# A macaron block on one core: token-major y sums, a tail by batches, held-back expert weights, and part of B·dt·x made from diagonals

## Chip, cores and metric

One core of a Trainium2 chip runs the whole program. The metric is the device time of one execution in microseconds (us), lower is better; the kernel before has a median of 459.05 us over 3 runs (457.26 to 459.73).

## What is computed

The input is x, 2 batches of 1024 tokens with 128 features, all fp32. The reference chains three residual blocks:

```python
x = x + 0.5 * ffn(_layernorm(x), router_w, router_b, w1, w2)
x = x + mamba(_layernorm(x), ...)
x = x + 0.5 * ffn(_layernorm(x), router_w, router_b, w1, w2)
```

`ffn` routes each token to one of 8 experts (argmax of softmax logits), applies `silu(a) * g @ w2[e]` with `a, g = split(x @ w1[e])`, and scales by the top probability. `mamba` is a selective state space layer with 256 inner channels and 16 states:

```python
xc, z = split(x @ W_in);  xc = silu(causal_conv4(xc))
dt_r, Bm, Cm = split(xc @ W_x);  dt = softplus(dt_r @ W_dt + b_dt)
h = exp(dt[..., None] * A) * h + (dt * x_t)[..., None] * B_t[:, None, :]   # for every token, in order
y_t = sum over s of h[..., s] * C_t[s]
out = _layernorm(((y + xc * D_skip) * silu(z)) @ W_out)
```

## The kernel before, in words

Tokens lie in 16 tiles of 128 (NT), two batches of 8 tiles (TB), chunks of 512 tokens (CH). Channels lie in two halves of 128 (NH). There are three blocks of code, each with a hand-written order on every engine, and semaphores between the engines; a block begins when all engines have left the one before.

**The expert layer** (`ffn_sems` L218 to `ffn_tensor` L562, run twice). Tokens are normalised and scored, then sorted by expert into 23 slots of 128 rows. SyncE stores the rows to HBM (`store_rows`, L344); GpSimd gathers one slot at a time (`gather`, L364), 8 slots ahead, and scatters results (`scatter`, L370). ScalarE normalises a slot (L534), TensorE turns it (L622), VectorE copies the expert's w1 into a ring of 3 (`pick`, L479), TensorE makes both hidden halves (L634) and the output (L646), VectorE gates (L488) and adds (L497). TensorE runs spare matmuls in waits (`keep_warm`, L327). In the first run SyncE loads the experts' w1 and w2 (L675, L676), with the row store ahead of expert 5 (`SPLIT`), then the other weights (L688); VectorE and TensorE wait for all of the experts' weights (L503, L614).

**The projections** (L1084 to L1321): layer norm, W_in, convolution, W_x, W_dt and softplus by chunks. z is made channel-major.

**The recurrence** is a loop over 64 units (batch b, state s, half h, in this order; a pair is both halves of one state), each over 1024 tokens:
- ScalarE scales 8 tiles of dtx (tokens on partitions) by B's column for a pair (`scale`, L928), and makes exp(dt·A) for each unit (`decay`, L938).
- TensorE turns the 8 scaled tiles back into PSUM (`inject`, L983). Two such buffers exist (`SLOTS`).
- VectorE runs the scan (L876) into a ring of 4 (`H_RING`).
- GpSimd multiplies by C, which SyncE broadcasts from HBM (L775), into a ring of 3 (L789).
- TensorE adds this to y with two 512-column matmuls against the identity (`add`, L998). y is channel-major in 4 PSUM banks.

TensorE's order in unit k is inject(k+2), add(k-1). Work for batch 1 is put between units of batch 0: VectorE at k = 5, 17 (L882), 9, 21 (L889), 13, 25 (L813), and at k = 16 and 26 (`LATE_TURN`) TensorE turns a chunk of dtx in the buffer that the scan has just left (L855), ScalarE copies it out (`hold_turned`, L830), and only then inject(k+2) can follow. GpSimd adds ln_b to the rows behind units 38 and 46 (L796).

**The tail.** The last product runs on VectorE (L901). Then VectorE adds the skip term (L864) and gates (L868); TensorE projects with W_out (L1016), ScalarE copies rows out (L946), and all 16 tiles are normalised together (L258 to L298), scaled (L759) and added (L764), GpSimd taking the last 4 tiles. When the odd tiles are normalised, TensorE runs 16 spare matmuls (L1052), and the block ends when all engines are through.

Of the kernel before, what the change touches and what calls it, by code (L numbers as in the profile page):

```python
# [13 lines left out]
P = 128  # L14
EPS = 1e-5
GROUP = 4


def macaron_kernel(nc, x_in, W_in, conv_w, conv_b, W_x, W_dt, b_dt, A_log, D_skip, W_out, ln_g, ln_b,
# [27 lines left out]
    SPLIT = 5  # L47
# [5 lines left out]
    with ExitStack() as ctx:  # L53
# [10 lines left out]
        x_rows = nc.dram_tensor("x_rows", (N, D), F32).ap()  # L64

# [85 lines left out]
        TB = L // P  # L151
        assert (C_RING + HC_RING + CPB) * L == E * 2 * F and CPB == B == NH == 2
# [33 lines left out]
        H, dA, scaled = carve((P, H_RING, L), (P, DECAY_RING, L), (P, SCALED_RING * TB, NH * P))  # L186
# [6 lines left out]
        silu_z = sb("silu_z", [P, NH, N])  # L193
# [11 lines left out]
        loaded_w = sem("loaded_w")  # L205
# [12 lines left out]
        def ffn_sems(tag, n):  # L218
            xs_before = [16 * n * len(range(k, SLOT_TILES, XS_RING)) for k in range(XS_RING)]
            f = {n: sem(f"{tag}_{n}") for n in (  # L220
                "var_ready", "std_ready", "shift_ready", "xT_psum", "xT_ready", "router_psum", "router_ready", "logits_psum", "sub_ready",
# [5 lines left out]
            f["ys_stored"] = [sem(f"{tag}_ys_stored{k}") for k in range(YS_RING)]  # L227
            return f

        xs_loaded = [sem(f"xs_loaded{k}") for k in range(XS_RING)]  # L230
        x_back = [sem(f"x_back{g}") for g in range(NG)]
        FF = [ffn_sems("ffn0", 0), ffn_sems("ffn1", 1)]
        M = {n: sem(f"m_{n}") for n in (
            "A_exp", "neg_A_ready", "pads_clear", "xc_psum", "z_psum", "xc_pre_ready", "silu_z_ready",
            "conv_step", "xc_ready", "proj_psum", "relu_act", "relu_dve", "dtxT_dve", "skip_added", "hC_last", "late_added", "v_psum", "soft_abs_ready", "soft_exp_ready",
            "soft_ln_ready", "round_ready", "err_ready", "log_ready", "dve_err_ready", "dve_log_ready", "dt_ready",
            "dtx_ready", "bc_ready", "x_plus_b", "dtxT_psum", "dtxT_ready", "B_cols_psum", "B_cols_ready",
            "scaled_ready", "dBx_psum", "dA_ready", "scan_done", "hC_ready", "summed", "yz_ready", "o_psum",
            "o_ready", "w1_again")}
        M["c_stored"] = [sem(f"m_c_stored{b}") for b in range(B)]  # L240
# [99 lines left out]
        def wait_scattered(sp, f):  # L340
            for k in range(YS_RING):
                sp.wait_ge(f["ys_stored"][k], 16 * ((SLOT_TILES - 1 - k) // YS_RING + 1))
# [39 lines left out]
        def ffn_vector(dve, f, arrives, w1_signal, w1_count):  # L382
# [280 lines left out]
        with nc.Block() as block:  # L663
            @block.sync
            def _(sp):
# [701 lines left out]
```

## Time and profile before

| | value |
|---|---|
| median of 3 runs | 459.05 us |
| the profiled execution, its own time | 460.79 us |
| its span, first to last instruction | 458.9 us |
| mean granted TensorE clock | 0.936 of full |
| busy: TensorE / VectorE / ScalarE / GpSimd | 89% / 72% / 62% / 57% |
| DMA | 38.98 MB, mean 85 GB/s |

The span is shorter than the execution's own time by 1.9 us, which lie outside the first and last instruction. Busy shares are means over three blocks with different limits, so they don't say what bounds the time. PE is TensorE's matmuls, PEld its weight loads, DVE VectorE, ACT ScalarE, POOL GpSimd, SP SyncE. An fp32 matmul shows as two records, a transpose as one. Matmul durations include the pipeline's latency; the pitch of a series is what counts.

### The profile page before, as it was taken

Reading aid. Unit: us, or ns where it says so; the run is one execution under the profiler, and the core shown is the slowest. Engines: PE = TensorE matmul, PEld = TensorE weight load, DVE = VectorE, ACT = ScalarE, POOL = GpSimd, SP = SyncE. Lnnn points to the kernel's source line nnn. Section 1 sums busy time; section 2 is a strip of 40 time slices with the busy share of each in tenths; the row PEclk is TensorE's granted clock in tenths of the full one; section 3 lists DMA queues with packets and bytes.
Section 4 is the critical chain, followed back from the end, with each engine's and each line's share of the span. In section 5 each row is a group of like instructions: output and inputs, shape, how many; then the busy total and the mean of one; then the engine's idle time right before and its main releaser. Section 6 shows DMA issues by size and latency. Waiting matters only on the chain. (4 is left out here: it accounts for less than half of the span.)

```text
span 458.9 us, 7517 instructions
## 1 busy us (share of the span) xinstructions
PE 410.0 (89%) x2516; PEld 316.7 (69%) x2516; DVE 329.2 (72%) x492; ACT 286.3 (62%) x546; POOL 263.5 (57%) x188
## 2 busy tenths in 40 slices
PE   7848999994999799995998999999994896999994
PEld 7848999994533555554555566665654886999994
DVE  3734666643997989893996998888887784666652
ACT  3204444421879999997999999999905222444440
POOL 3043666532010299993896999999940205577633
PEclk9776999997999999997999999999998678999998
DMA  7992111103000312222122232322208031221100
GB/s 215 313 278 47 42 49 51 39 24 110 1 4 21 126 46 93 91 97 88 46 94 91 95 112 86 123 92 95 89 13 354 1 96 29 45 52 48 48 25 29
DMA packets 25158, 38.98 MB, mean 85 GB/s; under 512 B 4449, under 2 KB 17314, under 8 KB 25122
## 3 DMA queue, kind: packets, MB, share of 16 engines
q1 hardware_dynamic: 22178, 32.38, 21.5%
q0 software_dynamic: 2944, 6.13, 5.4%
q8 instruction: 21, 0.34, 0.3%
q14 instruction: 15, 0.12, 0.1%
HBM read 33.19 MB, written 5.31 MB: 84 GB/s over the span
## 5 line engine op out<-in xcount | busy, mean ns | idle before, releaser
L789 POOL TENSOR_TENSOR w_sb<-phase,w_sb 128x1024 f32<-128x1024 f32 x63 | 153.5, 2482 | 17.0 <-DVE phase L876 16.4
L876 DVE TENSOR_TENSOR_SCAN phase<-phase,psum 128x1024 f32<-128x1024 f32 x64 | 144.2, 2278 | 25.7 <-PE psum L983 21.8
L998 PE MATMUL psum<-w_sb,ident 128*128 128x512 f32 x256 | 120.9, 597 | 0.0
L928 ACT ACTIVATE phase<-dtxT,B_cols 128x256 f32<-128x256 f32 x256 | 105.4, 493 | 4.8 <-PE psum L983 4.3
L634 PE MATMUL psum<-phase 128*128 128x128 f32 x736 | 93.8, 283 | 0.0
L983 PEld LDWEIGHTS psum<-ident,phase 128*128 128x128 f32 x512 | 61.4, 143 | 44.6 <-issue 18.5
L634 PEld LDWEIGHTS psum<-phase 128*128 128x128 f32 x736 | 90.0, 200 | 0.1
L983 PE MATMUL psum<-ident,phase 128*128 128x128 f32 x512 | 71.3, 280 | 8.7 <-ACT dtxT L830 6.5
L364 POOL DMA_INDIRECT phase<-token_rows,token_row x46 | 45.3, 984 | 57.6 <-DMA token_rows<-x_tok 22.7
L938 ACT ACTIVATE phase<-dt,neg_A 128x1024 f32<-128x1024 f32 x64 | 69.9, 1134 | 0.0
L998 PEld LDWEIGHTS psum<-w_sb,ident 128*128 128x128 f32 x256 | 44.7, 194 | 32.8 <-issue 32.5
L548 ACT ACTIVATE phase<-psum 128x512 f32<-128x512 f32 x46 | 27.5, 598 | 51.7 <-PE psum L634 51.7
L330 PE MATMUL psum<-ident 128*128 128x128 f32 x232 | 40.7, 352 | 15.8 <-ACT xn_tok L298 7.2
L488 DVE TENSOR_TENSOR phase<-phase,psum 128x512 f32<-128x512 f32 x46 | 31.7, 688 | 30.4 <-PE psum L634 30.4
L330 PEld LDWEIGHTS psum<-ident 128*128 128x128 f32 x232 | 38.7, 262 | 17.1 <-ACT xn_tok L298 7.4
L479 DVE COPY phase<-w_sb 128x1024 f32 x46 | 31.9, 694 | 24.6 <-issue 23.3
L646 PE MATMUL psum<-w_sb,phase 128*128 x368 | 48.1, 275 | 0.0
L646 PEld LDWEIGHTS psum<-w_sb,phase 128*128 128x128 f32 x368 | 44.4, 192 | 0.1
L534 ACT ACTIVATE phase<-phase 128x128 f32<-128x128 f32 x46 | 22.8, 495 | 29.2 <-DMA phase<-token_rows,token_row 29.2
L370 POOL DMA_INDIRECT x_rows<-phase,token_row x23 | 22.6, 981 | 25.4 <-DVE phase L497 24.8
L370 POOL DMA_INDIRECT out<-phase,token_row x23 | 22.9, 995 | 20.9 <-DVE phase L497 20.3
L497 DVE SCALAR_TENSOR_TENSOR phase<-psum,phase 128x128 f32<-128x128 f32 x46 | 16.1, 351 | 12.7 <-PE psum L646 12.2
(170 smaller groups left out, 336.5 us busy)
## 6 DMA issues: line engine op xcount, KB each, us to landing
w_sb<-c_rows SPq DMA_DIRECT2D x32, 512.0 KB, 3.5
w_sb<-ffn_w SPq DMA_DIRECT2D x16, 512.0 KB, 7.2
token_rows<-x_tok SPq DMA_DIRECT2D x8, 264.0 KB, 4.6
w_sb<-ffn_w SPq DMA_DIRECT2D x8, 256.0 KB, 7.5
x_tok<-attn_x SPq DMA_DIRECT2D x4, 256.0 KB, 4.2
x_tok<-x_rows SPq DMA_DIRECT2D x4, 256.0 KB, 3.9
phase<-token_rows,token_row POOLq DMA_INDIRECT x46, 2.8
x_rows<-phase,token_row POOLq DMA_INDIRECT x23, 2.7
```

The source lines that it names most:

```text
L330: nc.tensor.matmul(psum[:, bank, 0:P], ident[:], ident[:], start=True, stop=True)
L364: nc.gpsimd.indirect_dma_start(xs_sb[:, t % XS_RING, :], None, token_rows, bass.IndirectOffsetOnAxis(ap=token_row[:, t:t + 1], axis=0)).th ...
L370: nc.gpsimd.indirect_dma_start(into, bass.IndirectOffsetOnAxis(ap=token_row[:, t:t + 1], axis=0), ys_sb[:, t % YS_RING, :], None).then_inc ...
L479: nc.vector.tensor_copy(w1_tile[:, t % W1_RING, :], w1_sb[:, ds(e * (2 * F), 2 * F)]).then_inc(f["w1_ready"], 1)
L634: last = nc.tensor.matmul(psum[:, 2 * k + part, c * P:(c + 1) * P], w1_tile[:, t % W1_RING, part * F + c * P:part * F + (c + 1) * P], xsT_ ...
L646: last = nc.tensor.matmul(ys_bank(t), u_sb[:, t % U_RING, c * P:(c + 1) * P], w2_sb[:, ds(e * (FC * D) + c * D, D)], start=(c == 0), stop= ...
L789: nc.gpsimd.tensor_tensor(hC[:, k % HC_RING, :], H[:, k % H_RING, :], C_sb[:, j % C_RING, :], ALU.mult).then_inc(M["hC_ready"], 1)
L876: nc.vector.tensor_tensor_scan(H[:, k % H_RING, :], dA[:, k % DECAY_RING, :], dBx_bank[k % SLOTS], 0.0, ALU.mult, ALU.add).then_inc(M["sca ...
L928: nc.scalar.activation(scaled[:, (j % SCALED_RING) * TB + t, :], dtxT[:, tile, :], ACT.Copy, scale=B_cols[:, tile, s:s + 1]).then_inc(M["s ...
L938: nc.scalar.activation(dA[:, k % DECAY_RING, :], dt[:, h, batch[b]], ACT.Exp, scale=neg_A[:, h * S + s:h * S + s + 1]).then_inc(M["dA_read ...
L983: last = nc.tensor.transpose(dBx_bank[k % SLOTS][:, t * P:(t + 1) * P], scaled[:, (j % SCALED_RING) * TB + t, h * P:(h + 1) * P], ident[:])
L998: mm = nc.tensor.matmul(psum[:, Y_AT + 2 * h + q, :], ident[:], hC[:, k % HC_RING, q * CH:(q + 1) * CH], start=b > 0 and s == 0, stop=s == ...
```

## The change

- **Expert weights** 5 to 7 of the first expert layer are issued only when slot 2 has been gathered; SyncE itself waits for the weights and counts experts as landed; `pick` waits for its expert by that count, and the waits for all weights go. The spare matmuls ahead of the slots are 24 where they were 12, in both expert layers.
- **Zeroed scratch.** GpSimd zeroes 128 x 2048 of `dt`, and SyncE copies it four times (4 MB in all) into a new HBM tensor `B_diag` during the first expert layer.
- **Diagonals.** SyncE stores B's columns for the last two tiles of each batch, element by element, on the diagonals of 128 x 128 matrices in `B_diag` (3 states early, the other 13 and the 16 of batch 1 ahead of pair 3), and loads two such matrices (128 KB) for each pair, ahead of C's load. ScalarE scales 6 tiles a pair; TensorE makes the other 2 of a unit by a matmul of dtx's tile with the diagonal.
- **Token-major y.** `add` is 8 transposes of the product that accumulate in PSUM. The skip term of both batches is 16 small matmuls a batch, behind units 8 to 22. z is made token-major; the gate is one product for 4 tiles; its result is turned before W_out.
- **Order.** ScalarE copies the late dtx out ahead of the decay; the ln_b additions go behind the loop.
- **Tail by batches.** Batch 0 is normalised, scaled and added before batch 1's statistics; GpSimd takes 2 tiles.

```diff
@@ first block, SyncE
-                    if e == SPLIT:
+                    if e == EARLY_EXPERTS:
                         store_rows(sp, FF[0])
...
+                        sp.wait_ge(loaded_w[0], 32 * EARLY_EXPERTS)
+                        sp.sem_inc(experts_landed, EARLY_EXPERTS)
+                        sp.wait_ge(xs_loaded[2], 16)
...
+                sp.wait_ge(loaded_w[1], 32 * (E - EARLY_EXPERTS))
+                sp.sem_inc(experts_landed, E - EARLY_EXPERTS)
...
+                sp.wait_ge(M["zeros_ready"], 1)
+                for b in range(B):
+                    for half in range(2):
+                        states = slice(half * S // 2, (half + 1) * S // 2)
+                        sp.dma_start(B_diag[b, states].rearrange("s j (p n) -> (s j p) n", p=P).rearrange(
+                            "(p r) n -> p (r n)", p=P), dt[:, 0, :]).then_inc(M["diag_clear"], 16)
@@ ffn_vector, pick / ffn_tensor
+                if arrives:
+                    dve.wait_ge(experts_landed, e + 1)
...
-            keep_warm(12, 0)
-            pe.wait_ge(loaded_w, 16 * 2 * E)
+            keep_warm(24, 0)
@@ recurrence_sync
+            def store_diagonals(b, states):
+
+                sp.wait_ge(M["B_cols_ready"], b + 1)
+                for t in range(DIAG_TILES):
+                    sp.dma_start(diagonal(b, states, t), B_cols[:, b * TB + ACT_TILES + t, states],
+                                 allow_slow_non_contiguous=True).then_inc(M["diag_stored"][b], 16)
+
+            def load_diagonals(j):
+
+                b, s = PAIRS[j]
+                stores = 1 if b or s < EARLY_STATES else 2
+                sp.wait_ge(M["diag_stored"][b], 16 * DIAG_TILES * stores)
+                if j == 2:
+                    sp.wait_ge(M["dtxT_psum"], CPB)
+                if j >= DIAG_RING:
+                    sp.wait_ge(M["dBx_psum"], NH * (j - DIAG_RING + 1))
+                sp.dma_start(diag[j % DIAG_RING], B_diag[b, s].rearrange("j (p n) -> p j n", p=P)
+                             ).then_inc(M["diag_loaded"][j % DIAG_RING], 16)
+
+            store_C(0)
+            sp.wait_ge(M["diag_clear"], 16 * 2 * B)
+            store_diagonals(0, slice(0, EARLY_STATES))
+            store_C(1)
             for j, (b, s) in enumerate(PAIRS):
+                if j == EARLY_STATES:
+                    store_diagonals(0, slice(EARLY_STATES, S))
+                    store_diagonals(1, slice(0, S))
+                load_diagonals(j)
@@ recurrence_tensor: inject, add, skip
+                for t in range(DIAG_TILES):
+                    at = ACT_TILES + t
+                    last = nc.tensor.matmul(dBx_bank[k % SLOTS][:, at * P:(at + 1) * P],
+                                            dtxT[:, b * TB + at, h * P:(h + 1) * P], diag[j % DIAG_RING][:, t, :],
+                                            start=True, stop=True)
...
-                for q in range(CPB):
-                    mm = nc.tensor.matmul(psum[:, Y_AT + 2 * h + q, :], ident[:],
-                                          hC[:, k % HC_RING, q * CH:(q + 1) * CH], start=b > 0 and s == 0,
-                                          stop=s == S - 1)
+                for t in range(TB):
+                    mm = nc.tensor.matmul(y_at(t, h), hC[:, k % HC_RING, t * P:(t + 1) * P], ident[:], is_transpose=True,
+                                          start=not s and not h and t % 2 == 0, stop=k % KB == KB - 1 and t % 2 == 1)
...
+                if k == K - 1:
+                    turn_yz(0)
+                    turn_yz(1)
                 if k >= 1:
                     add(k - 1)
+                    if (k - 1) % KB in SKIP_BEHIND:
+                        skip((k - 1) // KB, SKIP_BEHIND.index((k - 1) % KB))
...
             add(K - 1)
-            for b in range(B):
-                project(b)
+            project(0)
+            turn_yz(2)
+            project(1)
+            turn_yz(3)
+            project(2)
+            project(3)
@@ recurrence_vector, tail
-                dve.wait_ge(M["summed"], KB * (b + 1) - NH + h + 1)
...
+                dve.wait_ge(M["summed"], KB * (b + 1))
+                rows = silu_z[:, g * GROUP:(g + 1) * GROUP, :].rearrange("p j m -> p (j m)")
+                nc.vector.tensor_tensor(rows, y_bank[q], rows, ALU.mult).then_inc(M["yz_ready"], 1)
...
+            norm_variance(dve, norm, y_row, written, batch_tiles[0])
+            norm_rstd(dve, norm, batch_tiles[0], 1)
+            finish(0, batch_tiles[0])
+            norm_variance(dve, norm, y_row, written, batch_tiles[1])
+            norm_rstd(dve, norm, batch_tiles[1], 2)
+            chain(dve, finish(1, slice(HALF, POOL_TILES.start)))
@@ recurrence_scalar
             for j in range(1, len(PAIRS)):
-                decay(NH * j)
                 if NH * j - DECAY_RING in LATE_TURN:
                     late = LATE_TURN.index(NH * j - DECAY_RING)
                     hold_turned(CPB + late, dBx_bank[LATE_TURN[late] % SLOTS])
+                decay(NH * j)
...
+            hold_yzT(0)
+            hold_yzT(1)
+            rows_out(0)
+            hold_yzT(2)
+            rows_out(1)
+            hold_yzT(3)
+            rows_out(2)
+            finish(0)
+            rows_out(3)
+            finish(1)
```

`finish` on VectorE normalises the batch's even tiles, waits for the odd ones, scales all of the batch's tiles by ln_g and adds them to x; on ScalarE it takes the deviation and normalises the odd tiles.

## Rows read from the trace of the kernel before

**Rows 1.** Window of the loop: us, busy (records) PE, PEld, DVE, ACT, POOL; clock, DMA, GB/s

```profile
159.20:342.40 183.20, 176.10 (x786) 105.77 (x785) 156.80 (x75) 168.16 (x315) 161.55 (x67) 0.98 0.24 84
```

**Rows 2.** Groups by line, the scan: busy us, mean ns, idle before it

```profile
L876 DVE TENSOR_TENSOR_SCAN phase<-phase,psum 128x1024 f32<-128x1024 f32 x64 | 144.2, 2278 | 25.7 <-PE psum L983 21.8 <-issue 2.7 <-ACT phase L938 1.1
```

**Rows 3.** Timeline of the loop: start, us, engine, line, count

```profile
203.82 3.29 ACT L928 ACTIVATE phase<-dtxT,B_cols 128x256 f32<-128x256 f32 x8
209.09 3.28 ACT L928 ACTIVATE phase<-dtxT,B_cols 128x256 f32<-128x256 f32 x8
...
305.97 1.04 PE L983 MATMUL psum<-ident,phase 128*128 128x128 f32 x8
306.84 1.88 PE L998 MATMUL psum<-w_sb,ident 128*128 128x512 f32 x4
308.56 1.04 PE L983 MATMUL psum<-ident,phase 128*128 128x128 f32 x8
```

**Rows 4.** Timeline, GpSimd and VectorE in the loop

```profile
157.79 5.05 POOL L1080 TENSOR_TENSOR dtxT<-w_sb,dtxT 128x1024 f32<-128x1024 f32 x2 [23.24 <-DVE dtxT L809]
162.78 9.37 POOL L789 TENSOR_TENSOR w_sb<-phase,w_sb 128x1024 f32<-128x1024 f32 x4
226.41 13.66 POOL L789 TENSOR_TENSOR w_sb<-phase,w_sb 128x1024 f32<-128x1024 f32 x5 [0.23 <-DVE phase L876]
...
216.37 4.46 DVE L876 TENSOR_TENSOR_SCAN phase<-phase,psum 128x1024 f32<-128x1024 f32 x2 [7.53 <-PE psum L983]
```

**Rows 5.** Timeline, start of the slots: first expert layer, then second

```profile
26.88 0.17 DVE L469 TENSOR_TENSOR token_row<-all_row,again_row 128x7 uint32<-128x7 f32 x1
28.17 1.18 POOL L364 DMA_INDIRECT phase<-token_rows,token_row  x1 [22.66 <-DMA token_rows<-x_tok]
36.49 3.76 PE L634 MATMUL psum<-phase 128*128 128x128 f32 x16
...
379.56 2.92 PE L330 MATMUL psum<-ident 128*128 128x128 f32 x24
381.88 1.02 POOL L364 DMA_INDIRECT phase<-token_rows,token_row  x1 [21.52 <-DVE token_row L469]
386.65 3.59 PE L634 MATMUL psum<-phase 128*128 128x128 f32 x16
```

**Rows 6.** Windows, columns as in rows 1: starts of slots, a stretch of transposes

```profile
36.50:41.80 5.30, 5.30 (x26) 5.30 (x26) 2.66 (x4) 1.91 (x5) 2.78 (x3) 0.50 0.28 60
386.70:390.00 3.30, 3.30 (x17) 3.30 (x17) 0.00 (x0) 1.35 (x3) 2.39 (x4) 0.50 0.20 41
...
154.60:157.90 3.30, 1.79 (x13) 1.43 (x13) 3.25 (x5) 2.88 (x7) 0.10 (x1) 1.00 0.00 0
```

**Rows 7.** DMA: loads in 33.2 to 36.2, row store in 373.5 to 378.5; C's loads

```profile
q1 hardware_dynamic: 1270, 0.15, 36.8%
...
q1 hardware_dynamic: 2112, 1.08, 87.2%
...
w_sb<-c_rows SPq DMA_DIRECT2D x32, 512.0 KB, 3.5
```

**Rows 8.** Timeline of the tail

```profile
342.04 1.22 DVE L868 TENSOR_TENSOR silu_z<-psum,silu_z 128x1024 f32<-128x1024 f32 x1
342.23 7.38 PE L1016 MATMUL psum<-W_out_sb,silu_z 128*128 128x128 f32 x64
349.65 0.59 ACT L946 COPY xnT<-psum 128x512 f32<-128x512 f32 x1 [1.20 <-PE psum L1016]
353.61 3.19 ACT L298 ACTIVATE xn_tok<-xnT,x_tok 128x128 f32<-128x128 f32 x8 [1.18 <-DVE x_tok L280]
355.66 1.89 DVE L759 TENSOR_TENSOR xn_tok<-xn_tok,ln_g_sb 128x512 f32<-128x512 f32 x3
356.85 6.63 PE L330 MATMUL psum<-ident 128*128 128x128 f32 x32 [7.24 <-ACT xn_tok L298]
357.59 3.92 DVE L764 TENSOR_TENSOR x_tok<-x_tok,xn_tok 128x512 f32<-128x512 f32 x3
```

More of the change, by code:

```diff
@@ L764, in add_rows, with diagonal, store_C @@
+        def add_rows(engine, tiles):
+            rows = x_tok[:, tiles, 0:D]
+            normed = xn_tok[:, tiles.start * D:tiles.stop * D].rearrange("p (j d) -> p j d", d=D)
             return engine.tensor_tensor(rows, rows, normed, ALU.add)
+        EARLY_STATES = 3
+        def diagonal(b, states, t):
+            first = B_diag[b, states.start, t, 0:1]
+            return bass.AP(first.tensor, first.offset, [[P + 1, P], [2 * P * P, states.stop - states.start], [1, 1]])
         def recurrence_sync(sp):
-            for c in range(NC):
-                sp.wait_ge(M["bc_ready"], c + 1)
-                sp.dma_start(c_rows[:, chunk[c]], proj_sb[R + S:BC, c, :]).then_inc(M["c_stored"][c // CPB], 16)
+            def store_C(b):
+                for c in range(b * CPB, (b + 1) * CPB):
+                    sp.wait_ge(M["bc_ready"], c + 1)
+                    sp.dma_start(c_rows[:, chunk[c]], proj_sb[R + S:BC, c, :]).then_inc(M["c_stored"][b], 16)
+            def store_diagonals(b, states):
[17 more added lines that the diff above has]
+            store_C(1)
@@ L957, in recurrence_scalar @@
             act.wait_ge(M["dtxT_dve"], 1)
-            scale(0, range(GROUP, TB))
+            scale(0, range(GROUP, ACT_TILES))
             decay(1)
@@ L978, in inject @@
                 j, h = divmod(k, NH)
+                b = PAIRS[j][0]
                 if k >= SLOTS:
                     pe.wait_ge(M["scan_done"], k - SLOTS + 1)
-                for t in tiles:
-                    pe.wait_ge(M["scaled_ready"], TB * j + t + 1)
-                    last = nc.tensor.transpose(dBx_bank[k % SLOTS][:, t * P:(t + 1) * P],
-                                               scaled[:, (j % SCALED_RING) * TB + t, h * P:(h + 1) * P], ident[:])
-                if tiles.stop == TB:
-                    last.then_inc(M["dBx_psum"], 1)
+                for t in range(ACT_TILES):
+                    pe.wait_ge(M["scaled_ready"], ACT_TILES * j + t + 1)
+                    nc.tensor.transpose(dBx_bank[k % SLOTS][:, t * P:(t + 1) * P],
+                                        scaled[j % SCALED_RING][:, t, h * P:(h + 1) * P], ident[:])
@@ L988, in add, with y_at @@
+                last.then_inc(M["dBx_psum"], 1)
+            def y_at(t, h):
+                return psum[:, Y_AT + t // 2, (t % 2) * NH * P + h * P:(t % 2) * NH * P + (h + 1) * P]
             def add(k):
                 b, s, h = UNITS[k]
[L991 to L992 removed]
+                if b and not s and not h:
+                    pe.wait_ge(M["yz_ready"], b * CPB)
                 if k == K - 1:
@@ new lines, in turn_yz @@
+            def turn_yz(g):
+                pe.wait_ge(M["yz_ready"], g + 1)
+                if g < CPB:
+                    pe.wait_ge(M["scan_done"], K - SLOTS + 1)
+                if g % CPB:
+                    pe.wait_ge(M["yzT_ready"], g)
+                for j in range(GROUP):
+                    for h in range(NH):
+                        at = (j * NH + h) * P
+                        last = nc.tensor.transpose(yzT_bank[g][:, at:at + P], silu_z[:, g * GROUP + j, h * P:(h + 1) * P],
+                                                   ident[:])
+                last.then_inc(M["yzT_psum"], 1)
@@ L1017, in project @@
+            def project(c):
+                pe.wait_ge(M["yzT_ready"], c + 1)
+                if not c:
+                    pe.wait_ge(M["scan_done"], K)
+                for j in range(GROUP):
+                    rows = slice(c * CH + j * P, c * CH + (j + 1) * P)
+                    for h in range(NH):
+                        mm = nc.tensor.matmul(o_bank[c][:, j * D:(j + 1) * D], yzT[:, h, rows], W_out_sb[:, h, :],
                                               start=(h == 0), stop=(h == NH - 1))
-                    mm.then_inc(M["o_psum"], 1)
+                mm.then_inc(M["o_psum"], 1)
```

224 lines of the change are left out of this document (119 added, 105 removed).

## The prediction

> **What bounds the kernel now.** I read the windows by stage first, then the groups by line of the longest stage, then its timeline. The loop takes 183.2 of 458.9 us, with TensorE busy for 176.1 and ScalarE for 168.2 of them at nearly full clock [rows 1]. The scan, through which every unit passes, waited 25.7 us, 21.8 of them for `inject` [rows 2]: the bound is in front of VectorE. In batch 1 `inject` returns every 2.59 us (305.97 to 308.56): 0.87 for 8 transposes (0.109 each) and 1.72 for the 4 records of `add` (0.43 each), with no gap [rows 3]. ScalarE is as tight: a pair takes 5.27 us (203.82 to 209.09), 2.64 a unit, 3.29 of the pair being 8 scalings, 0.41 each [rows 3]. Back to back the scan's pitch is 2.18 (4.46 less one of 2.28) [rows 2, 4], and GpSimd's 2.33 (9.37 less 2.38, by 3) [rows 4]. At 2.59 a unit batch 1 takes 83 us, so batch 0 took 100: there ScalarE is behind, and where dtx is turned late the scan stood still for 7.5 us [rows 4].
>
> **The loop.** TensorE's unit becomes 14 transposes (6 in `inject`, 8 in `add`) and 2 fp32 matmuls of 128 columns. The second kind is 4 records at 0.115, the pitch of W_out's 64 records in 7.38 [rows 8]. 14 x 0.109 + 4 x 0.115 = 1.99 us; the skip term adds 0.46 behind 16 of 64 units, 2.1 on the mean. Accumulating transposes don't occur in the trace; their price lies between a transpose's 0.109 and a matmul's two records, 0.23, and I take the transpose, since the operation is the same but for the accumulation; at the upper end a unit would be 2.96. ScalarE loses 2 of 8 scalings, 0.82 a pair: 4.45, or 2.22 a unit. So TensorE and ScalarE fall below VectorE (2.18) and GpSimd (2.33), and **GpSimd's product becomes the bound**. Beside an inserted VectorE operation it takes 3.33 (13.66 for five is 3 x 2.33 and 2 x 3.33) [rows 4]; there are six such. Its first unit starts at 162.8 in both kernels, behind its own two subtractions [rows 4]. 162.8 + 63 x 2.33 + 6 x 1.0 = 315.6. At the change of batch both gates must be through before add(32), and the scan for unit 35 comes 1.1 late: 316.7. The late turns of dtx: `hold_turned` goes ahead of a decay (1.0) and behind 6 scalings, not 8 (0.8), and the scan runs up to three units (7 us) ahead of GpSimd, so this hole is covered; without that lead it would show again. Behind product 61 (314.4) TensorE now has add(61) 0.9, a turn 0.9, its copy 1.0, a turn 1.0, and two adds of 0.9: the last sum is there at 320.0 and not at 342.4 [rows 8]. **Loop: -22.4.**
>
> **The diagonals.** Loads of 128 KB a pair run beside C's of 512 KB, which land in 3.5 us [rows 7], at a DMA share of 0.24 [rows 1]: covered; they stand ahead of C on SyncE, and GpSimd waits for C, but both are asked for two pairs early. The stores are the unknown. Ahead of pair 3 there are 2 x 128 x (13 + 16) = 7424 elements of 4 bytes, 464 for each of 16 engines, on the queue that then has to bring diagonal 3 and C for pair 3. The small loads took 0.368 x 3.0 us x 16 / 1270 packets = 14 ns each, the row store to HBM (528 bytes a packet) 0.872 x 5.0 x 16 / 2112 = 33 ns [rows 7]. SyncE reaches these stores at about 156.8, when the second chunk of dtx is turned (in 154.6 to 157.9 [rows 6]). Product 6 is due at 162.8 + 6 x 2.33 + 1.0 = 177.8. Before it come a scan of 2.3, an `inject` of 1.1, the load (at most C's 3.5) and the stores' own landing (an estimate of 1.8, half of C's): 8.7 in all, so 12.3 us are free. 464 x 14 is 6.5, no stall; 464 x 33 is 15.3, a stall of 3.0. I take the second, as it is the row of a store to HBM. **Diagonals: +3.0** (0 to much more, see the rivals).
> The Trainium skill's "DMA: Bandwidth & Descriptors", section Specifications, says that below 512 B a DMA engine does a read-modify-write, so a 4-byte store should not be cheaper than a large one; by the load row the result would be 435.6 us, by the store row, which this rule favours, 438.6. No row here has a 4-byte store.
>
> **First expert layer.** Token numbers are ready at 27.05, but the first gather starts at 28.17, behind the row store, whose packets share the queue with the last three experts; the first hidden matmul is at 36.49 [rows 5]. The second layer has no such load: gather 381.88, matmul 386.65, 4.8 later [rows 5]. So 27.1 + 4.8 = 31.9: -4.6. Then 26 records ran in 5.3 us at half clock [rows 6]; at 0.115 they take 3.0, and with 24 spare matmuls where there were 12 the engine has worked until just before. Of these 2.3 I take 1.7, as ScalarE's and VectorE's steps don't shrink. **-6.3**, bounds -3 (the clock stays low) and -7. The held weights are needed only behind the slots of five experts. Zeroing 4 MB, GpSimd's memset, and the later weights lie beside slots with a DMA share of 0.2 to 0.3 [rows 6]: nothing, since gathers run 8 slots ahead; without this lead a slowed gather would show at once. z's matmuls stream as many columns as before, the copies are as large: nothing, between -0.5 and +0.5.
>
> **The tail**, from the last sum on. W_out for 4 tiles: 1.84; turn 0.9; again 1.84; copy out 0.59 [rows 8]: batch 0's rows at +5.3. From the end of the last copy (350.24) to the first normalisation (353.61) it took 3.4 [rows 8], here 4.3, as ScalarE first copies turned and projected rows: +9.6. ScalarE's 4 tiles 1.6 (3.19 by 8), VectorE's scale 8 x 0.158 and add 8 x 0.327 (1.89 and 3.92 by 12): +15.1. Only then batch 1's statistics, 4.3 with four tiles more: +19.4; 4 tiles 1.6: +21.0; then the 32 spare records, 6.6 at low clock [rows 8]: +27.7. VectorE's own rest (6 x 0.485) ends at +23.9. Before, the same point was 363.5 - 342.4 = 21.1. **Tail: +6.6**, bounds +4 and +8. What was one pass is now two in a row on VectorE, and only W_out overlaps. The w1 load follows the last sum as before and is hidden by the tail and the routing.
>
> **Second expert layer.** The 12 spare matmuls more run from 382.5 to about 385.4 (2.92 for 24 records [rows 5]) in what was a gap, after which 17 records ran at half clock in 3.3 us [rows 6]; at 0.115 they take 2.0. **-1.3**, bounds -1.4 and +0.5 (they delay the first turn).
>
> **Sum.** -22.4 + 3.0 - 6.3 + 6.6 - 1.3 = -20.4. The profiled execution of 460.79 (span 458.9 and 1.9 around it) becomes 440.4; it is 1.7 above the median of the runs, 459.05, which becomes **438.6**.
>
> **Rivals.**
> *The stores of the diagonals stop the loop.* The stall is 464 x p - 12.3 us, p the time of one store on one engine. All else gives -23.4, so the change is worth nothing at p = 77 ns and slower by over 0.5% from 82 ns; at 100 ns it is +10.7, 469.7. For: no row shows such a store, and they are scattered over 4 MB. Against: the two prices seen are 14 and 33. Chance 0.05 beyond 77 ns, 0.08 between 40 and 77 (442 to 459).
> *Transposes don't keep the clock up.* TensorE would run 18 records of twice 0.11 in a unit, 3.96 us; 64 units are 253, not 183: +70, with the other terms 528. Against: from 154.6 to 157.9 it ran nothing but 13 transposes, and the granted clock stayed at 1.00, the 2.4 GHz level [rows 6]. Chance 0.02.
> The Trainium skill's "TensorE: Matmul & The Clock Gate", section Part 4: PE-mode transpose, says that transposes do not count as activity in the same way and don't engage the full rate; by that rule the loop runs at 1.2 GHz. The stretch above speaks against it.
> *Batch 0 keeps its pace*, since its holes come from the order and not from ScalarE's load: only batch 1 gains, 32 x (2.59 - 2.33) = 8.3. -8.3 - 6.3 + 6.6 - 1.3 = -9.3: 449.8. For: four engines now wait for one another within a lead of 3 to 4 units. Chance 0.12.
> *The tail costs nothing*: 432.0. Chance 0.07.
> *The held weights do nothing*, because the row store was late by itself: 444.9. Chance 0.06.
>
> **Numbers.** My forecast proper has 0.60, 434 to 444. The range of 430 to 452 takes in the tail's rival, the weights', batch 0's and part of the stores'. Runs of this kernel differ by up to 0.5%, so about that can be told from no change: faster 0.92, same 0.01 (p near 77 ns), slower 0.07.
>
> **What would show it.** GpSimd's product back to back at a pitch of 2.33 with few gaps, and the scan waiting for it and not for `inject`; `inject` and `add` within 2.1 us a unit; ScalarE idle by about 0.1 a unit; the first hidden matmul near 32; the diagonals' stores done by about 163; the last sum some 26 us earlier in the trace; 28 us from it to the end of the spare matmuls. Wrong would be: TensorE's clock at 0.5 in the loop, products waiting for C or for scan 6 by over 10 us, or VectorE through with the tail at +15.

## The result, and the profile after

The changed kernel takes **445.12 us** (median of 9 runs, 443.95 to 447.40) against 458.64 for the kernel before (10 runs): ratio 0.971, 95% interval 0.969 to 0.974, so 13.5 us faster. In two later comparisons it had 0.968 and 0.973. The forecast was 438.6. Two further executions, the profiled one at 445.29 (span 443.5) and one at 448.17, are not in the median.

The time goes as follows, in us of the two traces. The first line is GpSimd's first product (L859, before L789), the second from there to the last sum on TensorE, the third from there to the first statistics of the second expert layer.

| Part | before | after | difference | forecast |
|---|---|---|---|---|
| up to the first product | 162.8 | 155.75 | -7.0 | -6.3 |
| first product to last sum | 179.6 | 167.2 | -12.4 | -22.4 + 3.0 |
| tail | 21.4 | 26.3 | +4.9 | +6.6 |
| second expert layer | 95.1 | 94.3 | -0.8 | -1.3 |

The groups by line over the loop come first, as [rows 2] had them for before.

```profile
core 0 of [0], span 443.5 us
L859 POOL TENSOR_TENSOR w_sb<-phase,w_sb 128x1024 f32<-128x1024 f32 x63 | 152.2, 2468 | 8.2 <-DVE phase L939 7.1 <-issue 0.4
L939 DVE TENSOR_TENSOR_SCAN phase<-phase,psum 128x1024 f32<-128x1024 f32 x63 | 139.5, 2268 | 4.8 <-PE psum L1085 4.2 <-issue 0.3
L1001 ACT ACTIVATE phase<-dtxT,B_cols 128x256 f32<-128x256 f32 x180 | 75.0, 497 | 6.0 <-PE psum L1085 5.7
L1011 ACT ACTIVATE phase<-dt,neg_A 128x1024 f32<-128x1024 f32 x61 | 67.0, 1140 | 3.8 <-DVE phase L939 3.7
L1103 PE MATMUL psum<-ident,w_sb 128*128 128x128 f32 x496 | 66.5, 278 | 6.5 <-DVE silu_z L932 3.3 <-POOL w_sb L859 1.8
```

The scan waited 25.7 us before over its 64 units [rows 2] and 5.4 now; 4.8 of that lie in the window of these rows, which has 63 of them. The first line's 8.2 us of idle time for 160.4 us says that GpSimd is the bound, as forecast. The windows of the slots' start (26 to 42), of the loop and of the tail, with columns as in [rows 1], show TensorE's clock:

```profile
core 0: us, PE busy (x) PEld busy (x) DVE busy (x) ACT busy (x) POOL busy (x), PEclk, DMA share, GB/s
26.00:42.00 16.00, 13.22 (x111) 12.26 (x110) 7.81 (x12) 6.88 (x17) 10.89 (x11) 1.00 0.67 189
155.70:323.00 167.30, 145.95 (x1220) 137.48 (x1221) 161.15 (x72) 143.69 (x248) 156.88 (x66) 0.98 0.40 115
323.00:349.30 26.30, 16.17 (x113) 15.81 (x112) 16.17 (x53) 7.86 (x16) 2.80 (x2) 0.74 0.41 160
```

In the loop TensorE runs transposes and few matmuls, and was granted 0.98: the 2.4 GHz level held. Most of the time missing against the forecast lies at two places where VectorE has an operation that reads and writes SBUF alone. The first is behind scan 5; the timeline of VectorE, then of GpSimd, from 163 to 176:

```profile
start us, us, engine line op out<-in xcount [idle before <-releaser]
160.93 4.46 DVE L939 TENSOR_TENSOR_SCAN phase<-phase,psum 128x1024 f32<-128x1024 f32 x2 [0.29 <-issue]
165.31 5.55 DVE L945 TENSOR_TENSOR xn_tok<-xn_tok,dtxT 128x1024 f32<-128x1024 f32 x1
170.78 4.45 DVE L939 TENSOR_TENSOR_SCAN phase<-phase,psum 128x1024 f32<-128x1024 f32 x2
```
```profile
162.75 7.02 POOL L859 TENSOR_TENSOR w_sb<-phase,w_sb 128x1024 f32<-128x1024 f32 x3
173.18 4.69 POOL L859 TENSOR_TENSOR w_sb<-phase,w_sb 128x1024 f32<-128x1024 f32 x2 [3.41 <-DVE phase L939]
```

The addition behind scan 5 (L945, a rounding correction to the logarithm from which batch 1's dt is made; `LATE_LOG` in the code) took 5.55 us; alone such an addition takes 1.2. Three products of GpSimd end at 169.77, 1.1 us before the addition does (170.86), and then GpSimd idles 3.41 us for scan 6, which stands behind the addition. The same at the loop's end, VectorE and then GpSimd:

```profile
306.80 6.93 DVE L939 TENSOR_TENSOR_SCAN phase<-phase,psum 128x1024 f32<-128x1024 f32 x3
313.77 8.04 DVE L964 TENSOR_TENSOR w_sb<-phase,w_sb 128x1024 f32<-128x1024 f32 x1
```
```profile
306.73 9.39 POOL L859 TENSOR_TENSOR w_sb<-phase,w_sb 128x1024 f32<-128x1024 f32 x4
316.02 4.71 POOL L863 TENSOR_TENSOR x_tok<-x_tok,ln_b_sb 128x1024 f32<-128x1024 f32 x2
```

VectorE's product for unit 63 is asked for at 313.77 and ends at 321.81, 1.1 us after GpSimd's product 62 and both `ln_b` additions (320.73). Nobody needs those additions before 336. TensorE stands still for it and then runs W_out slowly, with 0.65 of the clock granted from 322 to 326 (its timeline):

```profile
317.91 1.04 PE L1103 MATMUL psum<-ident,w_sb 128*128 128x128 f32 x8
321.87 1.09 PE L1103 MATMUL psum<-ident,w_sb 128*128 128x128 f32 x8 [2.92 <-DVE w_sb L964]
322.80 3.27 PE L1135 MATMUL psum<-W_out_sb,xc 128*128 128x128 f32 x16
```

The diagonals' stores, on SyncE's queue:

```profile
149.74 6.55 SPq L817 DMA_DIRECT2D B_diag<-B_cols  x4
158.91 0.36 SPq L829 DMA_DIRECT2D phase<-B_diag  x1
```

They begin at 149.7, 6.0 us ahead of the first product, as forecast (156.8 against 162.8). The DMA view from 153 to 158.9, where the queue has little else, counts 5827 packets at a share of 91.9%:

```profile
q1 hardware_dynamic: 5827, 0.04, 91.9%
```

0.919 x 5.9 us x 16 / 5827 is 14.9 ns a packet. The prediction had taken the 33 of the store row [rows 7], with 14 as the other end. Diagonal 3, asked for at 158.91, landed at 164.1, and TensorE used it for unit 6 from 164.50 on without a wait (its timeline):

```profile
164.50 0.61 PE L1085 MATMUL psum<-phase,dtxT 128*128 128x128 f32 x4
```

Scan 6 could start only at 170.78, behind the addition. So the stores delayed nothing here.

### The profile page after: what moved, and what is told of

It is laid out like the page before. It is cut to its first block and busy times, and to the rows that moved or that the text cites. A ratio compares the mean times of both kernels' runs of the same rounds, so it can differ in the third digit from the quotient of the medians.

```text
span 443.5 us, 8657 instructions
## 1 busy us (share of the span) xinstructions
PE 384.7 (87%) x3052; PEld 355.6 (80%) x3052; DVE 336.7 (76%) x499; ACT 266.3 (60%) x487; POOL 266.6 (60%) x189
## 5 line engine op out<-in xcount | busy, mean ns | idle before, releaser
L859 POOL TENSOR_TENSOR w_sb<-phase,w_sb 128x1024 f32<-128x1024 f32 x63 | 152.2, 2468 | 8.2 <-DVE phase L939 7.1
L649 PE MATMUL psum<-phase 128*128 128x128 f32 x736 | 89.6, 275 | 0.0
L1001 ACT ACTIVATE phase<-dtxT,B_cols 128x256 f32<-128x256 f32 x192 | 80.1, 497 | 6.4 <-PE psum L1085 5.7
L1103 PE MATMUL psum<-ident,w_sb 128*128 128x128 f32 x512 | 68.6, 278 | 9.4 <-DVE silu_z L932 3.3
L1103 PEld LDWEIGHTS psum<-ident,w_sb 128*128 128x128 f32 x512 | 58.4, 143 | 13.0 <-POOL w_sb L859 5.6
L1076 PE MATMUL psum<-ident,phase 128*128 128x128 f32 x384 | 55.4, 281 | 12.1 <-DVE phase L939 9.9
L343 PE MATMUL psum<-ident 128*128 128x128 f32 x280 | 45.3, 335 | 18.4 <-ACT xn_tok L311 9.8
L343 PEld LDWEIGHTS psum<-ident 128*128 128x128 f32 x280 | 43.2, 246 | 19.6 <-ACT xn_tok L311 10.0
L1076 PEld LDWEIGHTS psum<-ident,phase 128*128 128x128 f32 x384 | 43.9, 143 | 17.3 <-DVE phase L939 14.0
L503 DVE TENSOR_TENSOR phase<-phase,psum 128x512 f32<-128x512 f32 x46 | 31.6, 688 | 26.8 <-PE psum L649 21.4
L1085 PE MATMUL psum<-phase,dtxT 128*128 128x128 f32 x256 | 40.0, 280 | 0.0
L1085 PEld LDWEIGHTS psum<-phase,dtxT 128*128 128x128 f32 x256 | 34.6, 196 | 0.0
```

The costliest lines, as they stand in the source:

```text
L343: nc.tensor.matmul(psum[:, bank, 0:P], ident[:], ident[:], start=True, stop=True)
L649: last = nc.tensor.matmul(psum[:, 2 * k + part, c * P:(c + 1) * P], w1_tile[:, t % W1_RING, part * F + c * P:part * F + (c + 1) * P], xsT_ ...
L859: nc.gpsimd.tensor_tensor(hC[:, k % HC_RING, :], H[:, k % H_RING, :], C_sb[:, j % C_RING, :], ALU.mult).then_inc(M["hC_ready"], 1)
L1001: nc.scalar.activation(scaled[j % SCALED_RING][:, t, :], dtxT[:, tile, :], ACT.Copy, scale=B_cols[:, tile, s:s + 1]).then_inc(M["scaled_re ...
L1076: nc.tensor.transpose(dBx_bank[k % SLOTS][:, t * P:(t + 1) * P], scaled[j % SCALED_RING][:, t, h * P:(h + 1) * P], ident[:])
L1085: last = nc.tensor.matmul(dBx_bank[k % SLOTS][:, at * P:(at + 1) * P], dtxT[:, b * TB + at, h * P:(h + 1) * P], diag[j % DIAG_RING][:, t, ...
```

## Experiments

**Theory A**: a VectorE operation that goes from SBUF to SBUF can't run beside a GpSimd product, and where GpSimd's next instruction is ready, it loses more than one turn. Rivals: that operation is slow by itself or for transfers (B); its delay is covered (C). **Theory E**: ScalarE would bound the loop without the diagonals. The times of the start differ between executions of one kernel: the first hidden matmul came at 30.17 in one trace of the changed kernel and at 34.11 in another, which had the clock at 0.50 from 10 to 20 us. So the traces are compared from GpSimd's first product on, and a difference of 1 or 2 us in the medians is not read as an effect.

**The changed kernel again.** 

> The changed kernel again, beside the next three kernels. Every theory: ratio to the kernel before 0.971 +- 0.004, last product on VectorE about 8 us, the first late insertion (the addition to log_late behind scan 5) 5 to 6 us.

444.03 us, ratio 0.968 (0.966 to 0.971). Last product 8.05 us, addition behind scan 5 5.57, first product to last sum 167.56.

**e1: the `ln_b` additions behind the last product.**

```diff
+            pool.wait_ge(M["hC_last"], 1)
             for b in range(B):
                 rows = x_tok[:, batch_tiles[b], 0:D]
```


> GpSimd's two ln_b additions wait until VectorE's last product is made. Theory A (VectorE's product of two SBUF operands is held up for as long as GpSimd has a next instruction ready, whatever that is): the last product ends 1.2 us behind GpSimd's product 62, so it takes 3.6 us and not 8.05, the last sum comes 4.5 us earlier, 440.6 us in all. Theory B (that product is slow by itself, or because of transfers or of TensorE's reads): it stays at 8 us, and the time at 445. Theory C (the wait goes, but the additions then hold VectorE's gates or TensorE up): last product 3.6 us, the time lower by less than 2 us.

442.50, 0.966 (0.963 to 0.970). In VectorE's timeline the last product takes 3.42:

```profile
310.65 4.62 DVE L940 TENSOR_TENSOR_SCAN phase<-phase,psum 128x1024 f32<-128x1024 f32 x2
315.30 3.42 DVE L965 TENSOR_TENSOR w_sb<-phase,w_sb 128x1024 f32<-128x1024 f32 x1
```

B falls. From the end of GpSimd's product 62 to the last sum it is 3.7 us, not 6.8 and 7.7 as in the first two traces of the changed kernel; from the last sum to the second layer's first hidden matmul 48.1, not 49.8 and 49.5. So 4.8 to 5.4 us are gone in the trace; the median is only 1.5 lower, with intervals that overlap. The sum gained 3 to 4 and not 4.5, as add(62) and add(63) now stand behind `turn_yz(1)` on TensorE, which waits for ScalarE's copy. By luck the addition behind scan 5 got in a turn earlier here (2.82 us), without any hole; the loop took 162.0.

**e2: product 5 held until the addition is done.**

```diff
+                if k == LATE_LOG[0]:
+                    pool.wait_ge(M["late_added"], 1)
```


> GpSimd's product 5 waits until VectorE's insertion behind scan 5 is done; nothing else changes. Theory A: the insertion takes 3.3 us and not 5.55 (the rest of product 4, then 1.2), scan 6 starts 2.2 us earlier, GpSimd's idle time there falls from 3.4 to about 1.2 us, twice over the loop ends 2 us earlier: 443 us. Theory B: the insertion stays at 5.5 us and GpSimd loses another 2.4 us: 447 us. Theory C (scan 6 waits for something else at that point): insertion 3.3 us, time unchanged at 445.

445.30, 0.969 (0.965 to 0.973). In the trace as A has it:

```profile
169.12 3.23 DVE L947 TENSOR_TENSOR xn_tok<-xn_tok,dtxT 128x1024 f32<-128x1024 f32 x1
172.28 4.45 DVE L941 TENSOR_TENSOR_SCAN phase<-phase,psum 128x1024 f32<-128x1024 f32 x2
```

GpSimd's hole is 1.25 and not 3.41, first product to last sum 165.95, 1.6 less than the changed kernel beside it. The times don't show it (+1.3, the wrong sign): within the starts' differences.

**e3: the stores three times.**

```diff
+                    for extra in range(2):
+                        sp.dma_start(diagonal(b, states, t, extra), B_cols[...],
+                                     allow_slow_non_contiguous=True).then_inc(M["diag_stored"][b], 16)
...
-                sp.wait_ge(M["diag_stored"][b], 16 * DIAG_TILES * stores)
+                sp.wait_ge(M["diag_stored"][b], 16 * DIAG_TILES * 3 * stores)
```


> Each store of diagonals is made three times (twice more into a scratch that nobody reads), and the load of a diagonal waits for all. Theory D (a 4-byte packet takes 13.7 ns, and the stores of the changed kernel end some 10 us before anybody needs them): they end at about 178 us of the trace and not 159, diagonal 3 is there at about 181, and the loop stands still ahead of unit 6 for 10 us: 455 us (452 to 458). Rival (the stores already cost 3 us in the changed kernel, each repeat costs its whole 9.4 us): +19, 464 us. Rival (they are covered by the lead of the rings even three times over): 445 us.

Median 461.06, 1.004 (1.001 to 1.007); the profiled execution 456.65. SyncE's queue in it:

```profile
168.51 3.80 SPq L821 DMA_DIRECT2D B_junk<-B_cols  x2
172.36 2.68 SPq L833 DMA_DIRECT2D phase<-B_diag  x1
```

Counted from the first product (154.34), diagonal 3 is asked for at 18.0, in the changed kernel at 3.2 (158.91 - 155.75): 14.9 later. It landed 7.1 us behind the asking, and TensorE waited for it:

```profile
179.50 1.22 PE L1089 MATMUL psum<-phase,dtxT 128*128 128x128 f32 x4 [16.26 <-DMA phase<-B_diag]
```

GpSimd's hole ahead of product 6 is 14.86 and not 3.41: 11.4 more. So here the stores bind. In the changed kernel diagonal 3 landed at 164.1, and scan 6 started at 170.78; less the 0.61 of the diagonals' matmuls it had some 6 us to spare. Part of this is the hole that the addition made; an estimate without the hole is 169.77 - 2.27 - 0.61 - 164.1 = 2.8 us. In the trace this fits theory D (+13.7 in the span to the run beside it, +10 expected), in the medians (+17) it lies nearer to the second theory; the others took 2 to 5 us more than the profiled one, at a granted clock of 0.925 to 0.929 and not 0.938, and why is open.

**e4: the diagonals alone undone**: eight tiles scaled and transposed, no scratch.

```diff
-        ACT_TILES, DIAG_TILES, DIAG_RING = TB - 2, 2, 4
+        ACT_TILES, DIAG_TILES, DIAG_RING = TB, 0, 4
...
```


> The diagonals alone are undone: ScalarE scales all eight tiles again, TensorE transposes all eight, no scratch, no stores and loads of diagonals; sums, tail and held weights stay as changed. Theory E (with token-major sums alone ScalarE is the bound, at its old pace of 2.64 us a unit, so that most of the loop's gain hangs on the diagonals): from GpSimd's first product to the last sum 176 to 180 us and not 167, 455 us in all. Rival (TensorE alone was the bound before; ScalarE only kept its pace): the loop stays at 167 us, 445 us in all.

451.82, 0.987 (0.982 to 0.991). The loop by line:

```profile
L845 POOL TENSOR_TENSOR w_sb<-phase,w_sb 128x1024 f32<-128x1024 f32 x63 | 153.7, 2467 | 18.8 <-DVE phase L925 11.3 <-issue 6.9
L925 DVE TENSOR_TENSOR_SCAN phase<-phase,psum 128x1024 f32<-128x1024 f32 x63 | 140.0, 2270 | 23.0 <-PE psum L1062 19.2 <-issue 3.3 <-ACT phase L997 0.5
L987 ACT ACTIVATE phase<-dtxT,B_cols 128x256 f32<-128x256 f32 x241 | 99.3, 496 | 4.0 <-PE psum L1062 4.0
```

ScalarE's 241 scalings are back, the scan waits 23.0 us, nearly as before, and first product to last sum is 175.6: 8.4 more than with the diagonals and only 4.0 less than before the change. Theory E holds for the loop, at the lower edge of its 176 to 180; the whole time is 3 us under the 455 expected. Two things stand beside it: the last product took 1.35 us and not 8, asked for 0.27 us before the end of GpSimd's product 62:

```profile
327.09 1.35 DVE L950 TENSOR_TENSOR w_sb<-phase,w_sb 128x1024 f32<-128x1024 f32 x1
```

And the hole behind the late turn at 16, which the forecast wanted covered by the lead, is back in full: 6.7 us ahead of product 18, against 0.3 with the diagonals.

This kernel has no diagonals' matmuls, and from 322 to 330 TensorE ran nothing but transposes, with the full clock granted:

```profile
322.00:330.00 8.00, 6.79 (x61) 6.34 (x60) 5.82 (x3) 4.85 (x5) 7.42 (x4) 1.00 0.00 1
```

**e5: weights not held.**

```diff
-                        sp.wait_ge(loaded_w[0], 32 * EARLY_EXPERTS)
-                        sp.sem_inc(experts_landed, EARLY_EXPERTS)
-                        sp.wait_ge(xs_loaded[2], 16)
...
+                sp.wait_ge(loaded_w[0], 32 * EARLY_EXPERTS)
+                sp.sem_inc(experts_landed, EARLY_EXPERTS)
```


> The last three experts' weights follow the row store at once, as before the change; all else is as changed. Theory F (the held weights brought some 4.9 us less about 1 for the spare matmuls): the first hidden matmul comes some 4 us later, 449 us. Rival (the row store and the gathers are late by themselves, and the gain comes from the warm clock alone): no change, 445 us.

449.62, 0.981 (0.977 to 0.985), against 0.971 for the changed kernel: +4.5 us. From the token numbers (ready at 26.9) to the first product (160.36) it is 133.5 us, in the traces of the changed kernel and of every run here with the same start 129.2 to 131.3: 2.2 to 4.3 more. The loop is as long as in the changed kernel, 167.33. So holding the weights brings about what theory F says. But the first hidden matmul comes 7.1 us behind the token numbers, with held weights 5.2 to 5.7 and before the change 9.4: the holding gives 1.3 to 1.9 us there and the rest later in the layer.

**e6: the last spare matmuls earlier.**

```diff
-            pe.wait_ge(M["out_norm"]["xn_odd"], NT // 2)
+            pe.wait_ge(M["out_norm"]["shift_ready"], 2)
             keep_warm(16, Y_AT)
```


> The 32 spare records at the end of the tail wait for batch 1's shift and not for its last normalised tile, so they start some 2 us earlier. Theory G (these matmuls are what the middle block's end waits for, as VectorE and GpSimd are through 2.6 to 3.2 us ahead of them): the block ends 2 to 2.6 us earlier, 442.8 us. Rival (the next layer then starts at half clock and loses as much): 445 us.

444.49, 0.969 (0.965 to 0.973): no difference that the times can tell. In the trace the last sum is 46.45 us ahead of the second layer's first hidden matmul, in the changed kernel 49.50 to 49.78: -3.1, and the layer's own length stays. Theory G holds in the trace alone.

**e7: a copy in place of the addition**, for chunk 2, so without its rounding correction.

```diff
-                    nc.vector.tensor_tensor(log_late[:, q], log_late[:, q], log_err[:, CPB + q], ALU.add
+                    if q == 0:
+                        step = nc.vector.tensor_copy(log_late[:, q], log_late[:, q])
...
```


> VectorE's insertion behind scan 5, an addition of two SBUF operands, is a plain copy of the same tile (the rounding correction of the logarithm is left out for chunk 2). Theory A (the hold-up comes with two SBUF operands): the copy takes 1.2 us or less wherever GpSimd stands, GpSimd's product beside it is not stretched, its idle time of 3.4 us there shrinks to 0 to 0.5, and the time is 442 us. Rival (any VectorE operation from SBUF to SBUF is held up): 3 to 5.6 us as before, 445 us.

446.61, 0.973 (0.968 to 0.978).

```profile
165.06 5.02 DVE L946 COPY xn_tok<-xn_tok 128x1024 f32<-128x1024 f32 x1
```

Theory A as I had put it falls: the number of operands is not what counts, the copy of one SBUF tile was held up for as long, and GpSimd's hole behind it was still 2.88 us. A copy of this size alone takes less than an addition, 0.69 us in the expert layer (the changed kernel's VectorE):

```profile
26.18 0.69 DVE L494 COPY phase<-w_sb 128x1024 f32 x1 [1.16 <-issue]
```

The 0.53 us between 5.55 and 5.02 are this difference, so the wait was the same. The scans, which read SBUF and PSUM, ran at 2.27 us beside GpSimd throughout.

The Trainium skill, "SBUF — State Buffer", section "SBUF: two separate sides", says that VectorE and GpSimd share one pair of ports as an exclusive lock, and that on VectorE's side both operations with two SBUF inputs and those in a two-port mode need it. By that rule the copy is held up in such a mode; its 5.02 us and the addition's 5.55 agree, and so does the undisturbed scan. How many of GpSimd's instructions such an operation waits for is read from the table behind e8.

**e8: a later request for the last product.** In the traces so far the operations that got in at the next boundary had been asked for 0.66 us or more after GpSimd's product began, those of the changed kernel that lost within 0.25. Was it that? (The expectation says that all lost ones lay within 0.25; the ones of e5 and e6 lost at 0.61 and 0.55.)

```diff
-            dve.wait_ge(M["summed"], K - HC_RING)
+            dve.wait_ge(M["summed"], K - HC_RING + 1)
```


> VectorE's last product waits for one sum more (add(61) and not add(60)), so that it is asked for about 1.2 us behind the start of GpSimd's product 62 and not 0.07 us; the ln_b additions stand where the change put them. Theory H (a VectorE operation is served at the next end of a GpSimd product if it is asked for 0.66 us or more behind that product's start, and loses that turn and the next if it is asked for within 0.25 us, as the insertions of the runs so far had it): it starts later, takes 2.5 us and ends 4.5 us earlier, the last sum comes 4.5 us earlier, 440 us. Rival (GpSimd goes ahead whenever its next instruction has nothing to wait for): the product ends where it did, 7 us long, and the time stays at 444.5.

445.83, 0.972 (0.968 to 0.977).

```profile
315.14 6.72 DVE L964 TENSOR_TENSOR w_sb<-phase,w_sb 128x1024 f32<-128x1024 f32 x1 [1.35 <-PE psum L1103]
```

Asked for 1.44 us into product 62, it still lost to both `ln_b` additions and ended at 321.86, where it had (321.81). Theory H falls. What the runs leave standing is this table, of the operations that were held up:

| Kernel, operation | of GpSimd's product left | GpSimd's next instruction was free to go since | took |
|---|---|---|---|
| changed, behind scan 5 | 2.15 | the same scan's end | 5.55 |
| weights not held (e5), behind scan 5 | 1.81 | the same scan's end | 5.23 |
| spares earlier (e6), behind scan 5 | 1.83 | the same scan's end | 5.22 |
| additions behind (e1), behind scan 5 | 1.74 | the same scan's end | 2.82 |
| changed, behind scans 13, 17, 21, 25 | 0.72 | the same scan's end | 1.80 |
| no diagonals (e4), last product | 0.27 | long ago | 1.35 |
| later request (e8), last product | 1.03 | long ago | 6.72 |
| changed, last product | 2.35 | long ago | 8.05 |
| additions behind (e1), last product | 2.34 | not free (waits) | 3.42 |

The third row's operation in VectorE's timeline of e6, and the fourth's in that of e1:

```profile
165.60 5.22 DVE L945 TENSOR_TENSOR xn_tok<-xn_tok,dtxT 128x1024 f32<-128x1024 f32 x1
```
```profile
169.30 2.83 DVE L946 TENSOR_TENSOR xn_tok<-xn_tok,dtxT 128x1024 f32<-128x1024 f32 x1
```

Where GpSimd's next instruction had long been free, it went ahead with 1.03 us or more of the running one left, and so did the one behind it; with 0.27 left VectorE got in. Where both became free at once, VectorE got in with up to 1.74 us left and lost from 1.81 on. That the time left decides is read from these few traces and not tested by itself; what sets the bounds stays open.

**e9: twelve spare matmuls.**

```diff
-            keep_warm(24, 0)
+            keep_warm(12, 0)
```


> Twelve spare matmuls ahead of the first gather's slot, as before the change, and not 24, in both expert layers. By the terms of the prediction: first layer +1.7, second +1.3, 447.5 us. By what the two traces show: second layer +0.8, and nothing in the first, where the clock was granted anyway: 445.3 us. Rival (fewer spares free the first turn and gain): 443.5 us.

448.30, 0.978 (0.974 to 0.982); the changed kernel beside it 447.17, 0.973 (0.970 to 0.976): the intervals overlap. From the second layer's first hidden matmul to the end it took 71.96, with 24 spares 70.6 to 71.1: the spares bring 0.9 to 1.4 there, and the prediction had 1.3. In the first layer the clock was 0.71 from 30 to 40 us, and 1.00 in the changed kernel. From the token numbers to the first product it took 131.1, in the traces with 24 spares and the same start 129.2 to 131.3: no loss that these traces can tell.

**e10: e1, e2 and e6 together**, with VectorE making products 62 and 63.

```diff
-            for k, (b, s, h) in enumerate(UNITS[:K - 1]):
+            for k, (b, s, h) in enumerate(UNITS[:K - 2]):
...
+            pool.wait_ge(M["hC_last"], 2)
...
+            for k in (K - 2, K - 1):
+                dve.wait_ge(M["summed"], k - HC_RING + 1)
...
+                if k >= K - 2:
+                    pe.wait_ge(M["hC_last"], k - K + 3)
```


> The changed kernel with GpSimd's product 5 behind VectorE's insertion, VectorE making products 62 and 63, the ln_b additions behind them, and the last spare matmuls waiting for the shift alone. By the parts: -1.6 for product 5, -4 for the last product (-1.1 more as GpSimd's product 62 is gone), -2 for the block's end: 436 us, 439 where the parts hide one another. Rival (product 62 on VectorE is held up by GpSimd's product 61, or its sum comes late): 441 us or more.

And the changed kernel beside it: 

> The changed kernel again, beside the next three. Every theory: ratio to the kernel before 0.970 +- 0.003; last product about 8 us, GpSimd idle for 3.4 us behind the insertion of scan 5.

Combined: **439.19** (6 runs, 436.57 to 440.70), ratio 0.957 (0.953 to 0.961). The changed kernel in the same comparison: 447.17, 0.973 (0.970 to 0.976); its last product took 8.04 us again. The intervals are apart: 7.4 us.

```profile
308.10 4.61 DVE L942 TENSOR_TENSOR_SCAN phase<-phase,psum 128x1024 f32<-128x1024 f32 x2
312.75 2.36 DVE L968 TENSOR_TENSOR w_sb<-phase,w_sb 128x1024 f32<-128x1024 f32 x2
```

VectorE makes both last products in 2.36 us, since GpSimd has nothing left to do. First product to last sum is 162.9 (167.3 in the kernel beside it), last sum to first hidden matmul 46.3 (49.8): 7.9 in all. TensorE's timeline shows what is late next:

```profile
313.76 1.04 PE L1127 MATMUL psum<-ident,silu_z 128*128 128x128 f32 x8
315.99 1.06 PE L1127 MATMUL psum<-ident,silu_z 128*128 128x128 f32 x8 [1.19 <-ACT xc L1021]
316.89 1.91 PE L1107 MATMUL psum<-ident,w_sb 128*128 128x128 f32 x16
318.64 1.95 PE L1139 MATMUL psum<-W_out_sb,xc 128*128 128x128 f32 x16
```

Both products are there at 315.1, but the sums run at 316.9, behind the second turn. W_out keeps its pace: 16 records in 1.95 us, and not 3.27.

## Why the prediction was partly right and partly wrong

**The bound and the direction were right.** GpSimd's product runs at the pitch of 2.33, the clock stays, ScalarE and TensorE have room. The rivals of the stores, the clock, batch 0 and the held weights fell: batch 0, from product 0 to product 32, went from 95.2 to 85.3 us, and the weights brought some 4.5 (e5). With 14 transposes and 2 matmuls a unit the granted clock was 0.98 over the loop; the rule that transposes don't engage the full rate (Trainium skill, "TensorE: Matmul & The Clock Gate", Part 4: PE-mode transpose) doesn't hold in it, nor in the 8 us of transposes alone of e4, at 1.00.

**The loop: forecast -19.4 with the stores, measured -12.4.** The loop's sum is the step that failed. From 162.8 it had GpSimd's product 62 end 153.9 us later, measured 160.4, and the last sum 3.3 behind that, measured 6.8. Against it the stores took none of their 3.0. The 7.0 us are:

- Behind scan 5 a hole of 3.41 us, where I had priced the insertion as one stretched product, +1.0: **+2.4**. The price came from insertions that had got in at a boundary [rows 4]. With ScalarE and TensorE ahead of the bound, the scans run ahead too; here the addition was asked for with 2.15 us of GpSimd's product left, before the change with 0.41, and it lost a turn.
- The late turns: holes of 1.2 and 0.3 us where I had put them behind the lead: **+1.5**. Without diagonals they were 2.5 and 6.7 (e4), so the lead did cover most.
- The crossing of the batches: holes of 0.4, 0.9 and 1.1, not 1.1 in all: **+1.3**.
- Gaps below 0.3 us between the products: **+1.3**, what remains of the 6.5 by which product 62 ended later.
- The last product: **+3.5**. I walked TensorE's chain at the end and took VectorE's product for free, though the change itself had moved the `ln_b` additions to just behind product 62. e1 and e10 show this part. Of the first, e2's trace shows that the hole goes from 3.41 to 1.25 when product 5 waits; its times don't show it.
- The stores: **-3.0**. Their packets took 14.9 ns, the load row's 14 and not the store row's 33, and diagonal 3 was there before it was needed.

The Trainium skill's "DMA: Bandwidth & Descriptors", section Specifications, has a read-modify-write below 512 B, which spoke for the dearer row. Whether one took place no trace shows; what the prediction drew from it, that a 4-byte store costs no less than a large one, the 14.9 ns here against 33 for 528 bytes speak against.

**The first expert layer: -6.3, measured -7.0.** 2.1 of that is a start that was earlier in this trace (token numbers ready at 24.95 and not 27.05), so the change's own part is 4.9; in the two later traces of the changed kernel, counted from the token numbers too, it is 6.6 and 6.3, against the one trace of before. The holding is worth 4.5 in the times (e5), and 4.6 was forecast, but not in the place forecast: all of it was to fall ahead of the first hidden matmul, where e5 shows 1.3 to 1.9, and another 2.4 came there without the holding (9.4 to 7.1). So the agreement of the two numbers is partly luck. The warm clock was to bring 1.7 more. The granted clock did rise, but e9 shows no loss without the added spares, so this term is not shown.

**The tail: +6.6, measured +4.9.** Order and end were right: the spare records started 20.4 us behind the last sum (forecast 21.0) and took 5.6 (forecast 6.6). As forecast they are what ends the block, though VectorE and GpSimd were through 2.6 us ahead (e6).

**The second expert layer: -1.3, measured -0.8**, and -1.3 and -0.8 in the two later traces of the changed kernel (93.7 and 94.2 us). By e9, which changes only the spares, they bring 0.9 to 1.4.

## What to carry to other kernels

When an engine becomes the bound, look at who shares something with it: an operation that used to slip in between its instructions can then wait for two or three of them. Put work that nobody needs yet behind the last operation of the critical path and not beside it. And price an insertion by the stretch in which it will stand, not by the stretch in which it stood.

## What the runs showed of the hardware

- VectorE's addition, product or copy from SBUF to SBUF (128x1024 fp32; 1.2 us alone, the copy 0.69) waited for two GpSimd instructions in a row (5.2 to 5.6 us; 5.02 for the copy) and for three (8.05), where those were free to go. The scan from PSUM never did.
- With 1.74 us of the running GpSimd instruction left it got in at the next boundary, with 1.81 not; where the next one had long been free, with 0.27 left and not with 1.03 (6.72 us). A wait on GpSimd's side let it in each time (3.42 and 3.23).
- TensorE was granted 1.00 of its clock over 8 us of transposes alone (e4), and 0.98 over a loop of 14 transposes and 2 matmuls a unit.
- 4-byte stores scattered in HBM took 14.9 ns a packet on one DMA engine, 528-byte packets 33; to issue the four transfers kept SyncE's queue busy for 6.55 us.
- Two traces of the same kernel differed by 4.7 us in span, 3.9 of it ahead of the first hidden matmul.
